# Softmax attentions of a transformer tower: TensorE, VectorE and ScalarE take the score units in rounds of two, and the value products begin one unit sooner

## The chip, the cores and the metric

The kernel runs on the 8 cores of one Trainium2 chip. The cores do not talk to each other: cores 0 to 3 (die 0) each compute a quarter of the tokens of batch 0, cores 4 to 7 (die 1) of batch 1, and all compute the shared parts again for themselves. The metric is the device time of the slowest core in microseconds (us).

## The reference

The input, 2 x 64 x 128 x 64, becomes 1,024 tokens of 64 features per batch; then four layers follow, each with an attention and a mixture of experts, every one on the normalised stream and added to it. The change concerns three attentions with a full softmax:

```
# layer 0: one head, 1024 x 1024 scores
x = nodes @ W;  A = softmax((x @ nodes.T) / 8);            out = A @ nodes
# layer 1: one head, with a relative bias
A = softmax(q @ k.T + rel_bias) * scale;                   out = layernorm((A @ v) @ proj_w + proj_b)
# layer 3: 8 heads; a core needs only its own 256 queries
A = softmax((q @ k.T) * SCALE) per head;                   out = (A @ v over all heads) @ Wout + bout
```

Layer 2's attention is linear and has a stage of its own. All arithmetic is float32.

## The kernel before, in words

`attention_stage` (L608) is called three times: "a0" and "a1" with 2 groups, "a3" with 4 groups (a pair of heads each). A group has UG = 4 **units**; a unit is 128 queries against 1,024 keys, so there are U = 8, 8 and 16 units. For each unit:

- TensorE computes the **scores** (L674; two products, which the profile shows as four instructions) into two of four PSUM banks, S_BANK, by turns.
- VectorE takes the row **maximum** (L779, then a small scaling L782; in a1 L769 and L773, with the bias added).
- ScalarE takes the **exponential** (L744) into one of two buffers `prob` and sums it.
- TensorE **transposes** the probabilities (L687; 16 instructions) into the one pair of banks T_BANK.
- VectorE copies the **first** half out of PSUM (L792) and ScalarE the **second** (L733), into `prob_t`.
- TensorE adds a quarter of the group's **value products** (L705; 4 products, 8 instructions). After four units ScalarE copies the sum, `a_o` (L752), TensorE makes the **output product** (L714; 4 instructions), VectorE scales it by the inverse sums (L822; L816 in a1), and GpSimd adds it to the stream (L841). In a1 VectorE adds it itself after a normalisation.

There is no planner: the order on each engine is written out by hand, as one loop over a step i, with semaphores between the engines. Step i holds, on TensorE: scores of unit i, transposes of i - 2, values of i - 6 (`i - UG - 2`), and the output product of group g at i = 11 + 4g. On ScalarE: second copy of i - 2, exponential of i, `a_o` of group g at 10 + 4g. On VectorE: maximum of i, first copy of i - 2, reciprocal, scaling of the output.

The waits that matter:

```
pe.wait_ge(p_ready.sem, p_ready(i - 1))      # scores i: exponential of i - 2 is done, banks free
pe.wait_ge(p_ready.sem, p_ready(u + 1))      # transposes u: exponential of u
pe.wait_ge(pt_first.sem, pt_first(u))        # transposes u: both copies of u - 1, there is one T_BANK pair
pe.wait_ge(pt_second.sem, pt_second(u))
act.wait_ge(p_turned.sem, p_turned(2 * u + 2))   # second copy u: transposes of u
act.wait_ge(maxed.sem, maxed(i + 1))             # exponential i: maximum of i
pe.wait_ge(pt_first.sem, pt_first(UG * (g + 1))) # first values of group g: all its units are copied
```

In a1 the scores of i wait for the biased logits of i - 2 instead of the exponential. `opening` makes the queries (and keys), and some small products ride along (`behind_scores`, `keep_even`, `keep_odd`); in front of the scores of unit 2 TensorE runs 5 filling products on idle data (L248, `keep_warm`). At the end of a stage more of these follow.

Of the kernel before, what the change touches and what calls it, by code (L numbers as in the profile page):

```python
# [28 lines left out]
P = 128  # L29
# [578 lines left out]
def attention_stage(tw, name, groups, QT, scale, query, keys, value, post, bias_strips, finish, out, beside=None,  # L608
# [25 lines left out]
    with ExitStack() as ctx:  # L634
# [12 lines left out]
        def parts(u):  # L647

            return u // UG, u % UG // QT, u % QT
# [1 line left out]
        def rows_of(half):  # L651
            return slice(D * half, D * half + D)

        @block.tensor
        def _(pe):
            tw.wait_turned(pe)
            opening.products(pe)
            for i in range(U + 2 * UG + 5):
                if i < U:
                    g, j, nt = parts(i)  # L660
                    if i == 2:
                        opening.wait_second(pe)
                        tw.keep_warm(T_BANK, filling)
                    if i >= 2:

                        if bias_strips is None:
                            pe.wait_ge(p_ready.sem, p_ready(i - 1))
                        else:
                            pe.wait_ge(biased.sem, biased(i - 1))
                    if i == 0:  # L670
                        opening.wait_first(pe)
                    for r in range(2):
                        row = slice(D * r, D * r + D)
                        mm = nc.tensor.matmul(ps[:, S_BANK + 2 * (i % 2) + r, :], query(g, j, nt)[row], keys[row, :],  # L674
                                              start=True, stop=True)
                    mm.then_inc(s_ready.sem, 1)
                    opening.behind_scores(pe, i)
                if 2 <= i < U + 2:
                    u = i - 2

                    pe.wait_ge(p_ready.sem, p_ready(u + 1))
                    if u >= 1:
                        pe.wait_ge(pt_first.sem, pt_first(u))
                        pe.wait_ge(pt_second.sem, pt_second(u))
                    for k in range(NT):
                        for half in range(2):
                            mm = nc.tensor.transpose(ps[:, T_BANK + half, k * D:(k + 1) * D],  # L687
                                                     prob[rows_of(half), u % 2, k * P:(k + 1) * P], tw.w("ident")[rows_of(half), rows_of(half)])
                            if k == NT - 1:
                                mm.then_inc(p_turned.sem, 1)  # L690
                g, s = divmod(i - UG - 2, UG)
                if 0 <= g < NG:


                    members = groups[g][0]
                    if s == 0:
                        pe.wait_ge(pt_first.sem, pt_first(UG * (g + 1)))
                        pe.wait_ge(pt_second.sem, pt_second(UG * (g + 1)))
                        if g >= 2:
                            pe.wait_ge(y_scaled.sem, y_scaled(g - 1))  # L700
                        else:
                            opening.wait_folded(pe, g)
                    for w in range(s * KPU, (s + 1) * KPU):
                        for j in range(2):
                            mm = nc.tensor.matmul(ps[64 * j:64 * j + 64, O_BANK + g % 2, 0:Q], value(members[j], 2 * (w % 4) + w // 4),  # L705
                                                  prob_t[:, g % 2, j, w, :], start=(w == 0), stop=(w == NT - 1))
                    if s == UG - 1:
                        mm.then_inc(o_ready.sem, 1)
                g, s = divmod(i - 2 * UG - 3, UG)
                if s == 0 and 0 <= g < NG:  # L710

                    pe.wait_ge(o_copied.sem, o_copied(g + 1))
                    for nt in range(QT):
                        mm = nc.tensor.matmul(ps[:, O_BANK + g % 2, nt * P:(nt + 1) * P],  # L714
                                              o_sb[:, g % 2, nt * P:(nt + 1) * P], post(g), start=True, stop=True)
                    mm.then_inc(y_ready.sem, 1)
            tw.keep_warm(S_BANK, warm)
            if behind:
                behind.keep_warm(pe, S_BANK)

        @block.scalar
        def _(act):
            opening.copies_even(act)
            for i in range(U + 2 * UG + 5):
                opening.keep_even(act, i)
                if 2 <= i < U + 2:
                    u = i - 2
                    g, j, nt = parts(u)

                    act.wait_ge(p_turned.sem, p_turned(2 * u + 2))  # L730
                    if g >= 2 and u % UG == 0:
                        act.wait_ge(o_ready.sem, o_ready(g - 1))
                    nc.scalar.copy(prob_t[:, g % 2, j, :, nt * P + D:(nt + 1) * P],  # L733
                                   ps[:, T_BANK + 1, :].rearrange("p (a b) -> p a b", a=NT)).then_inc(pt_second.sem, 1)
                if i < U:
                    g, j, nt = parts(i)

                    act.wait_ge(maxed.sem, maxed(i + 1))
                    if i >= 2:
                        act.wait_ge(p_turned.sem, p_turned(2 * (i - 1)))  # L740
                    source = ps[:, S_BANK + 2 * (i % 2):S_BANK + 2 * (i % 2) + 2, :].rearrange("p a b -> p (a b)")
                    if bias_strips is not None:
                        source = logits[:, i % 2, :]
                    nc.scalar.activation(prob[:, i % 2, :], source, ACT.Exp, bias=nmax[:, i:i + 1], scale=scale,  # L744
                                         accum_out=total[:, g, nt, j:j + 1]).then_inc(p_ready.sem, 1)
                g, s = divmod(i - 2 * UG - 2, UG)
                if s == 0 and 0 <= g < NG:

                    act.wait_ge(o_ready.sem, o_ready(g + 1))
                    if g >= 2:  # L750
                        act.wait_ge(y_ready.sem, y_ready(g - 1))
                    nc.scalar.copy(o_sb[:, g % 2, :], ps[:, O_BANK + g % 2, 0:Q]).then_inc(o_copied.sem, 1)  # L752

        @block.vector
        def _(dve):
            opening.copies_odd(dve)
            for i in range(U + 2 * UG + 5):
                if i < U:
                    g, j, nt = parts(i)
                    dve.wait_ge(s_ready.sem, s_ready(i + 1))  # L760
                    source = ps[:, S_BANK + 2 * (i % 2):S_BANK + 2 * (i % 2) + 2, :].rearrange("p a b -> p (a b)")
                    if bias_strips is not None:

                        qt = groups[g][1] + QT * j + nt
                        if i >= 2:
                            dve.wait_ge(p_ready.sem, p_ready(i - 1))
                        if i == 0:
                            dve.wait_ge(tw.strips_landed, 16)
                        nc.vector.tensor_tensor_reduce(  # L769
                            logits[:, i % 2, :], source, bias_strips[:, qt, :], 1.0, -3.0e38,  # L770
                            ALU.add, ALU.max, raw_max[:, i:i + 1]).then_inc(biased.sem, 1)
                        dve.wait_ge(biased.sem, biased(i + 1))
                        nc.vector.tensor_scalar(nmax[:, i:i + 1], raw_max[:, i:i + 1], -1.0, None, ALU.mult)\  # L773
                            .then_inc(maxed.sem, 1)
                    elif scale == 1.0:
                        nc.vector.tensor_reduce(nmax[:, i:i + 1], source, AX.X, ALU.max, negate=True)\
                            .then_inc(maxed.sem, 1)
                    else:
                        nc.vector.tensor_reduce(raw_max[:, i:i + 1], source, AX.X, ALU.max, negate=True)\  # L779
                            .then_inc(unscaled.sem, 1)  # L780
                        dve.wait_ge(unscaled.sem, unscaled(i + 1))
                        nc.vector.tensor_scalar(nmax[:, i:i + 1], raw_max[:, i:i + 1], scale, None, ALU.mult)\  # L782
                            .then_inc(maxed.sem, 1)
                opening.keep_odd(dve, i)
                if 2 <= i < U + 2:
                    u = i - 2
                    g, j, nt = parts(u)

                    dve.wait_ge(p_turned.sem, p_turned(2 * u + 1))
                    if g >= 2 and u % UG == 0:  # L790
                        dve.wait_ge(o_ready.sem, o_ready(g - 1))
                    nc.vector.tensor_copy(prob_t[:, g % 2, j, :, nt * P:nt * P + D],  # L792
                                          ps[:, T_BANK, :].rearrange("p (a b) -> p a b", a=NT)).then_inc(pt_first.sem, 1)
                g, s = divmod(i - UG - 1, UG)
                if s == 0 and 0 <= g < NG:

                    dve.wait_ge(p_ready.sem, p_ready(UG * (g + 1)))
                    nc.vector.reciprocal(inv[:, g], total[:, g]).then_inc(inv_ready.sem, 1)
                g, s = divmod(i - 2 * UG - 4, UG)
                if s == 0 and g == NG - 1 and following:  # L800

                    if n_add:
# [2205 lines left out]
```

## Time and profile before

| | |
|---|---|
| median of 3 runs | 363.83 us (363.28 to 364.37) |
| profiled execution | 363.0 us; its slowest core spans 361.2 us |
| spans of the 8 cores | 359.0 to 361.2 us; both dies 360.7 in the median |
| mean granted TensorE clock | 0.995 to 1.000 |
| TensorE matmuls busy | 325.2 us (90%) |
| VectorE busy | 210.5 us (58%) |
| ScalarE busy | 163.7 us (45%) |
| GpSimd busy | 52.1 us (14%) |

The three attentions take, from the first scores to the last output product, 26.0 us (25.16 to 51.18), 26.2 us (119.51 to 145.75) and 47.4 us (295.06 to 342.44), together some 100 us of the span. PE is TensorE's matmul side, PEld its weight loads, DVE VectorE, ACT ScalarE, POOL GpSimd. In a timeline a row gives the start, the duration, the engine, the line and the operation, how many of its kind were merged, and in brackets how long the engine was idle before it and what released it. Matmuls are pipelined, so the next group starts before the row of the one before ends; steps on TensorE are therefore read from start to start.

### The profile page before, as it was taken

What the parts mean: (1) busy time and instruction counts of PE and PEld (TensorE: products, weight loads), DVE (VectorE), ACT (ScalarE), POOL (GpSimd) and SP (SyncE); (2) the same over time, 40 slices, a digit from 0 to 9 for tenths busy, and PEclk for the clock granted to TensorE, in tenths of its full rate; (3) what the DMA queues carried; (4) which work ended last, traced back from release to release, by engine and by line L of the source; (5) the groups of instructions that cost most, each with busy time, mean ns of one, the idle gap of its engine ahead of it and who ended that gap; (6) DMA issues with size and microseconds to landing.
All of it is one profiled execution on the core that took longest, in us unless ns stands there. A gap on an engine that the chain in (4) does not pass through costs nothing.

```text
span 361.2 us, 6139 instructions; the slowest of 8 cores (359.0 to 361.2 us)
## 1 busy us (share of the span) xinstructions
PE 325.2 (90%) x2410; PEld 187.7 (52%) x2410; DVE 210.5 (58%) x606; ACT 163.7 (45%) x299; POOL 52.1 (14%) x77
## 2 busy tenths in 40 slices
PE   5888898999998989789899999999998898999996
PEld 4744564223224445443566756666753464565653
DVE  2058736566675784856573746647445269778252
ACT  1117735133311783241466566566464128767311
POOL 0020032000002020420521122322220020001220
PEclk9999999999999999989999999999999999999999
DMA  7994000499980000000000000000000000000000
GB/s 167 238 241 167 2 1 2 117 190 234 323 297 5 2 0 2 2 1 0 3 0 2 1 2 1 2 0 2 0 3 0 0 2 0 2 2 3 0 3 7
DMA packets 6617, 18.27 MB, mean 51 GB/s; under 512 B 1342, under 2 KB 3774, under 8 KB 6076
## 3 DMA queue, kind: packets, MB, share of 16 engines
q1 hardware_dynamic: 6588, 17.87, 19.2%
q8 instruction: 19, 0.31, 0.3%
q14 instruction: 10, 0.08, 0.1%
HBM read 17.54 MB, written 0.33 MB: 49 GB/s over the span
## 4 chain that ended last, share of the span: by engine, by line
PE 58%; DVE 23%; POOL 6%; ACT 4%; issue 3%; DMA 2%; SPq 1%; DVEq 0%; POOLq 0%
PE ps L1477 8%; PE ps L705 7%; POOL ln_rstd L446 6%; PE ps L674 6%; PE ps L1736 4%; PE ps L248 4%; DVE a_raw_max L779 3%; PE ps L687 3%; DVE ln_moments L430 3%; DMA series<-in_x 2%; PE ps L2530 2%; DVE a_prob_t L792 2%; PE ps L2538 2%; PE ps L1846 2%; PE ps L1570 2%
## 5 line engine op out<-in xcount | busy, mean ns | idle before, releaser
L248 PE MATMUL ps<-idle 128*128 128x512 f32 x198 | 60.1, 429 | 2.9 <-DVE ln_moments L430 1.6
L446 POOL TENSOR_TENSOR ln_rstd<-ln_widened,minus_half 128x4 f32<-128x4 f32 (+1 forms) x31 | 31.9, 1037 | 183.9 <-DVE ln_widened L439 183.9
L248 PEld LDWEIGHTS ps<-idle 128*128 128x128 f32 x198 | 35.6, 193 | 15.9 <-DVE ln_moments L430 4.7
L779 DVE TENSOR_REDUCE a_raw_max<-ps 128x1 f32<-128x1024 f32 x24 | 29.3, 1220 | 9.7 <-PE ps L674 9.7
L687 PEld LDWEIGHTS ps<-w_full,a_prob 64*128 64x128 f32 x512 | 20.2, 138 | 24.1 <-issue 23.4
L705 PE MATMUL ps<-a_prob_t,xn 128*64 128x256 f32 x256 | 32.7, 388 | 0.0
L744 ACT ACTIVATE a_prob<-ps,a_nmax 128x1024 f32<-128x1024 f32 x24 | 26.8, 1115 | 8.9 <-DVE a_nmax L782 8.8
L1503 ACT ACTIVATE x_silus<-ps 128x1024 f32<-128x1024 f32 x16 | 16.1, 1021 | 27.0 <-PE ps L1477 27.0
L1778 DVE TENSOR_TENSOR x_hid<-x_silus,ps 128x1024 f32<-128x1024 f32 x16 | 19.5, 1221 | 14.2 <-issue 12.6
L674 PE MATMUL ps<-xt,a_q 64*128 64x512 f32 x96 | 26.8, 637 | 0.7 <-ACT a_prob L744 0.5
L687 PE MATMUL ps<-w_full,a_prob 64*128 64x64 f32 x512 | 22.1, 225 | 5.9 <-DVE a_prob_t L792 5.2
L792 DVE COPY a_prob_t<-ps 128x512 f32<-128x512 f32 x32 | 21.9, 684 | 5.1 <-PE ps L687 5.1
L733 ACT COPY a_prob_t<-ps 128x512 f32<-128x512 f32 x32 | 18.7, 585 | 13.4 <-PE ps L687 13.4
L705 PEld LDWEIGHTS ps<-a_prob_t,xn 128*64 128x64 f32 x256 | 16.1, 136 | 7.8 <-DVE a_prob_t L792 0.7
L1477 PE MATMUL ps<-xt,early 64*128 64x512 f32 x64 | 17.6, 636 | 0.5 <-ACT x_silus L1503 0.5
L1736 PE MATMUL ps<-x_hid,w_full 128*64 128x512 f32 x64 | 17.3, 618 | 0.4 <-DVE x_hid L1778 0.4
L1477 PE MATMUL ps<-x_xs,early 64*128 64x512 f32 x64 | 16.9, 605 | 0.0
L841 POOL TENSOR_TENSOR h<-h,a_y 128x128 f32<-128x128 f32 x12 | 5.5, 457 | 65.0 <-DVE a_y L822 64.5
L1912 DVE TENSOR_TENSOR xp_hid<-xp_a,ps 128x1024 f32<-128x1024 f32 x7 | 8.5, 1220 | 10.1 <-PE ps L1831 10.1
L430 DVE BATCH_NORM_STATS2 ln_moments<-ps 128x6 f32<-128x128 f32 x32 | 7.8, 287 | 8.9 <-PE ps L2515 4.6
L2307 ACT ACTIVATE xt<-ps,w_full 128x256 f32<-128x256 f32 x12 | 6.8, 564 | 13.8 <-PE ps L2403 13.6
L1477 PEld LDWEIGHTS ps<-xt,early 64*128 64x128 f32 x64 | 4.9, 185 | 12.1 <-ACT x_silus L1503 10.0
(253 smaller groups left out, 539.0 us busy)
## 6 DMA issues: line engine op xcount, KB each, us to landing
bias_strips<-in_toeplitz SPq DMA_DIRECT2D x1, 4096.0 KB, 24.4
x_rows<-spread_rows SPq DMA_DIRECT2D x26, 128.0 KB, 5.4
w_full<-in_full SPq DMA_DIRECT2D x1, 2109.0 KB, 19.9
early<-in_early SPq DMA_DIRECT2D x2, 1028.0 KB, 13.3
mid<-in_mid SPq DMA_DIRECT2D x2, 866.0 KB, 10.6
series<-in_x SPq DMA_DIRECT2D x4, 256.0 KB, 7.9
series<-in_x SPq DMA_DIRECT2D x2, 320.0 KB, 6.2
qk_rows<-in_qk SPq DMA_DIRECT2D x1, 512.0 KB, 25.0
```

Source lines behind the costliest of these rows:

```text
L248: self.nc.tensor.matmul(self.ps[:, bank, :], self.idle[:, 0:P], self.idle[:, :], start=True, stop=True)
L446: pool.tensor_tensor(self.rstd[:, t], self.widened[:, t], self.tw.minus_half[:, t], ALU.pow)\
L674: mm = nc.tensor.matmul(ps[:, S_BANK + 2 * (i % 2) + r, :], query(g, j, nt)[row], keys[row, :], start=True, stop=True)
L687: mm = nc.tensor.transpose(ps[:, T_BANK + half, k * D:(k + 1) * D], prob[rows_of(half), u % 2, k * P:(k + 1) * P], tw.w("ident")[rows_of(h ...
L705: mm = nc.tensor.matmul(ps[64 * j:64 * j + 64, O_BANK + g % 2, 0:Q], value(members[j], 2 * (w % 4) + w // 4), prob_t[:, g % 2, j, w, :], s ...
L733: nc.scalar.copy(prob_t[:, g % 2, j, :, nt * P + D:(nt + 1) * P], ps[:, T_BANK + 1, :].rearrange("p (a b) -> p a b", a=NT)).then_inc(pt_se ...
L744: nc.scalar.activation(prob[:, i % 2, :], source, ACT.Exp, bias=nmax[:, i:i + 1], scale=scale, accum_out=total[:, g, nt, j:j + 1]).then_in ...
L779: nc.vector.tensor_reduce(raw_max[:, i:i + 1], source, AX.X, ALU.max, negate=True)\
L792: nc.vector.tensor_copy(prob_t[:, g % 2, j, :, nt * P:nt * P + D], ps[:, T_BANK, :].rearrange("p (a b) -> p a b", a=NT)).then_inc(pt_first ...
L1477: mm = nc.tensor.matmul(tw.ps[:, bank + r, :], tw.early[row, first:first + H0], tokens[row, :], start=True, stop=True)
L1736: mm = nc.tensor.matmul(ps[D * r:D * r + D, Y, :], tw.w("l0_w3")[:, e * D:(e + 1) * D], hid[:, e % 2, r * BANK:(r + 1) * BANK], start=(e = ...
L1778: nc.vector.tensor_tensor(hid[:, e % 2, :], silus[:, e % ups.buffers, :], tw_banks(tw, ups.second_bank(e)), ALU.mult)\
```

## The change

The loop of each engine now runs over rounds of two units (i = 0, 2, 4, ...), with the pieces as functions. The instructions and their waits are the same; their order within each engine is not:

- TensorE, round i: transposes of i - 2, scores of i, transposes of i - 1, scores of i + 1; then the output product, if one is due (group g at i = 10 + 4g); then the values of units i - 5 and i - 4. The 5 filling products stand ahead of round 2 as a whole.
- ScalarE: second copies of i - 2 and i - 1, exponentials of i and i + 1, then `a_o` (group g at i = 8 + 4g).
- VectorE: first copy of i - 2, maximum of i, first copy of i - 1, maximum of i + 1, then the reciprocal (i = 6 + 4g) and the output scaling (i = 10 + 4g).

```
-            for i in range(U + 2 * UG + 5):
-                if i < U:            # scores i
...
-                if 2 <= i < U + 2:   # transposes of i - 2
...
-                g, s = divmod(i - UG - 2, UG)       # values
...
-                g, s = divmod(i - 2 * UG - 3, UG)   # output product
...
+        last_round = U + UG + 2
...
+            for i in range(0, last_round + 1, 2):      # TensorE
+                if i == 2:
+                    opening.wait_second(pe)
+                    tw.keep_warm(T_BANK, filling)
+                for n in (i, i + 1):
+                    if 2 <= n < U + 2:
+                        turn(n - 2)
+                    if n < U:
+                        scores(n)
+                g, s = divmod(i - 2 * UG - 2, UG)
+                if s == 0 and 0 <= g < NG:
+                    outputs(g)
+                for n in (i - UG - 1, i - UG):
+                    if 0 <= n < U:
+                        values(n)
...
+            for i in range(0, last_round + 1, 2):      # ScalarE
+                for n in (i, i + 1):
+                    if 2 <= n < U + 2:
+                        second_copy(n - 2)
+                for n in (i, i + 1):
+                    opening.keep_even(act, n)
+                    if n < U:
+                        exponentials(n)
+                g, s = divmod(i - 2 * UG, UG)           # a_o
...
+            for i in range(0, last_round + 1, 2):      # VectorE
+                for n in (i, i + 1):
+                    if 2 <= n < U + 2:
+                        first_copy(n - 2)
+                    if n < U:
+                        maximum(n)
+                    opening.keep_odd(dve, n)
+                g, s = divmod(i - UG - 2, UG)           # reciprocal
...
+                g, s = divmod(i - 2 * UG - 2, UG)       # scaling of the output
```

## Rows read from the trace of the kernel before

**Rows 1.** Windows: stretch, its length, busy us of PE, PEld, DVE, ACT, POOL; clock, DMA, GB/s.

```profile
156.00:160.00 4.00, 4.00 (x17) 1.79 (x18) 3.56 (x43) 1.56 (x4) 0.00 (x0) 0.57 0.01 2
...
309.00:334.00 25.00, 25.00 (x267) 14.45 (x268) 19.16 (x33) 17.50 (x31) 0.91 (x2) 1.00 0.01 2
...
345.00:361.00 16.00, 11.90 (x59) 6.56 (x58) 6.06 (x31) 3.56 (x10) 1.50 (x4) 1.00 0.02 5
```

**Rows 2.** Chain that ended last, in order of time, third attention: start, us, what.

```profile
311.51 1.01 PE ps L705 x8
...
313.58 0.49 PE ps L687 x16
...
339.45 0.64 PE ps L714 x4
```

**Rows 3.** Timeline of the first attention, units 0 to 4.

```profile
27.78 1.11 ACT L744 ACTIVATE a_prob<-ps,a_nmax 128x1024 f32<-128x1024 f32 x1 [2.37 <-DVE a_nmax L782]
...
29.04 1.13 PE L674 MATMUL ps<-xt,a_q 64*128 64x512 f32 x4 [0.53 <-ACT a_prob L744]
...
30.00 0.66 PE L687 MATMUL ps<-w_full,a_prob 64*128 64x64 f32 x16
...
30.21 1.23 DVE L779 TENSOR_REDUCE a_raw_max<-ps 128x1 f32<-128x1024 f32 x1 [1.15 <-PE ps L674]
...
31.54 0.68 DVE L792 COPY a_prob_t<-ps 128x512 f32<-128x512 f32 x1
31.66 1.12 ACT L744 ACTIVATE a_prob<-ps,a_nmax 128x1024 f32<-128x1024 f32 x1 [0.35 <-DVE a_nmax L782]
32.14 1.22 DVE L779 TENSOR_REDUCE a_raw_max<-ps 128x1 f32<-128x1024 f32 x1
...
32.33 0.72 PE L687 MATMUL ps<-w_full,a_prob 64*128 64x64 f32 x16 [0.75 <-DVE a_prob_t L792]
...
32.92 1.13 PE L674 MATMUL ps<-xt,a_q 64*128 64x512 f32 x4
33.08 0.58 ACT L733 COPY a_prob_t<-ps 128x512 f32<-128x512 f32 x1 [0.21 <-PE ps L687]
```

**Rows 4.** Timeline of the third attention: its opening, and later values and ScalarE.

```profile
296.73 1.13 PE L674 MATMUL ps<-xt,a_q 64*128 64x512 f32 x4
...
297.79 1.42 PE L248 MATMUL ps<-idle 128*128 128x512 f32 x5
...
299.14 1.13 PE L674 MATMUL ps<-xt,a_q 64*128 64x512 f32 x4
...
299.35 1.11 ACT L744 ACTIVATE a_prob<-ps,a_nmax 128x1024 f32<-128x1024 f32 x1 [0.22 <-DVE a_nmax L782]
...
311.44 1.08 PE L705 MATMUL ps<-a_prob_t,xn 128*64 128x256 f32 x8
...
320.20 1.11 ACT L744 ACTIVATE a_prob<-ps,a_nmax 128x1024 f32<-128x1024 f32 x1 [0.35 <-DVE a_nmax L782]
...
321.31 0.36 ACT L752 COPY a_o<-ps 128x256 f32<-128x256 f32 x1
```

**Rows 5.** Timeline: ends of the first, second and third attention.

```profile
51.18 0.71 PE L714 MATMUL ps<-w_full,a_o 128*128 128x128 f32 x4 [0.47 <-ACT a_o L752]
...
122.14 1.15 ACT L744 ACTIVATE a_prob<-a_logits,a_nmax 128x1024 f32<-128x1024 f32 x1 [0.94 <-DVE a_nmax L773]
...
142.68 0.71 PE L714 MATMUL ps<-op_post,a_o 128*128 128x128 f32 x4
...
148.35 0.48 DVE L816 TENSOR_TENSOR a_out<-ps,a_inv 128x128 f32<-128x128 f32 x2
...
340.02 1.95 PE L705 MATMUL ps<-a_prob_t,xn 128*64 128x256 f32 x16
...
342.01 0.37 ACT L752 COPY a_o<-ps 128x256 f32<-128x256 f32 x1 [3.88 <-PE ps L705]
...
342.44 0.71 PE L714 MATMUL ps<-op_post,a_o 128*128 128x128 f32 x4 [0.47 <-ACT a_o L752]
```

More of the change, by code:

```diff
@@ new lines, in scores @@
+            def scores(i):
+                g, j, nt = parts(i)
+                if i >= 2:
+                    if bias_strips is None:
+                        pe.wait_ge(p_ready.sem, p_ready(i - 1))
+                    else:
+                        pe.wait_ge(biased.sem, biased(i - 1))
+                if i == 0:
+                    opening.wait_first(pe)
+                for r in range(2):
+                    row = slice(D * r, D * r + D)
+                    mm = nc.tensor.matmul(ps[:, S_BANK + 2 * (i % 2) + r, :], query(g, j, nt)[row], keys[row, :],
+                                          start=True, stop=True)
+                mm.then_inc(s_ready.sem, 1)
+                opening.behind_scores(pe, i)
@@ new lines, in turn @@
+            def turn(u):
+                pe.wait_ge(p_ready.sem, p_ready(u + 1))
+                if u >= 1:
+                    pe.wait_ge(pt_first.sem, pt_first(u))
+                    pe.wait_ge(pt_second.sem, pt_second(u))
+                for k in range(NT):
+                    for half in range(2):
+                        mm = nc.tensor.transpose(ps[:, T_BANK + half, k * D:(k + 1) * D],
+                                                 prob[rows_of(half), u % 2, k * P:(k + 1) * P], tw.w("ident")[rows_of(half), rows_of(half)])
+                        if k == NT - 1:
+                            mm.then_inc(p_turned.sem, 1)
@@ new lines, in values @@
+            def values(n):
+                g, s = divmod(n, UG)
+                members = groups[g][0]
+                if s == 0:
+                    pe.wait_ge(pt_first.sem, pt_first(UG * (g + 1)))
+                    pe.wait_ge(pt_second.sem, pt_second(UG * (g + 1)))
+                    if g >= 2:
+                        pe.wait_ge(y_scaled.sem, y_scaled(g - 1))
+                    else:
+                        opening.wait_folded(pe, g)
+                for w in range(s * KPU, (s + 1) * KPU):
+                    for j in range(2):
+                        mm = nc.tensor.matmul(ps[64 * j:64 * j + 64, O_BANK + g % 2, 0:Q], value(members[j], 2 * (w % 4) + w // 4),
+                                              prob_t[:, g % 2, j, w, :], start=(w == 0), stop=(w == NT - 1))
+                if s == UG - 1:
+                    mm.then_inc(o_ready.sem, 1)
@@ L723, in _ @@
             opening.copies_even(act)
[L724 to L746, printed above, removed]
@@ L756, in _ @@
             opening.copies_odd(dve)
[L757 to L794, printed above, removed]
```

104 lines of the change are left out of this document (55 added, 49 removed).

## The prediction, made before the changed kernel was run

> **What bounds the kernel now.** I read the table of windows first, to see which stages keep TensorE full: from 309 to 334 us, inside the third attention, it is busy 25.00 of 25.00 us at full clock [rows 1]. The chain in order of time says what a unit costs there: value products 1.01 us, scores 1.06 (from 312.52 to 313.58), transposes 0.49, and round again, 2.56 us a unit, all of it TensorE [rows 2]. Before the value products begin the timeline shows another bound. The maxima of two units start at 30.21 and 32.14, 1.93 us apart, and VectorE does nothing between but the maximum (its next instruction 1.33 later, at 31.54) and the first copy (0.60 until the next maximum) [rows 3]. So two regimes: 1.93 us a unit by VectorE in the first units, 2.56 by TensorE afterwards, then a tail of value products alone. The attentions' TensorE work hardly changes; what counts is the order.
>
> **Lags**, each from two rows. Exponential start to the matmul that waits for it: 27.78 to 29.04, 1.26. Scores to the transposes behind them: 29.04 to 30.00, 0.96; to the maximum: 29.04 to 30.21, 1.17. Maximum to its exponential: 30.21 to 31.66, 1.45 (the small scaling lies between). First copy 0.68, then 0.11 to the transposes at 32.33; those began just after a wait, and the scores follow 0.59 later, against 0.49 for transposes whose weights were loaded behind scores. Transposes to the copies: 32.33 to 33.08, 0.75; the second copy takes 0.58 [rows 2, 3]. Exponential start to the next ScalarE instruction: 320.20 to 321.31, 1.11 [rows 4]. End of a ScalarE copy to the matmul it frees: 342.01 + 0.37 to 342.44, 0.06; I take 0.08 because transposes load weights first [rows 5].
>
> **The change, part by part.** Nothing is added or removed: the same 16 transposes, 4 score and 8 value instructions a unit, no DMA, no queue of SP or GpSimd moved. Three things move.
>
> *1. Scores behind transposes; exponentials behind two second copies.* Call a round's units a and b: TensorE has T(a) S(a) T(b) S(b) with T two units back; ScalarE has copy(a) copy(b) exp(a) exp(b); VectorE copy, max, copy, max. There is one pair of transpose banks, so T(b) needs ScalarE's copy(a); this copy is queued behind exp(b) of the round before, and that exponential needs the round's last maximum. This closes a loop: max(b) to exp(b) 1.45, to the next copy(a) 1.11, copy and release 0.58 + 0.08, T(b) to S(b) 0.60, to max(b) 1.17: **4.99 us a round**, whatever TensorE has to do. Before, the same two units took 3.86 in the first regime. Queued behind the waiting T(b) are S(b) and the round's value products, and VectorE's second maximum waits for S(b).
>
> *2. Value products in pairs at the round's end.* In steady state TensorE alone needs T(a) 0.60 (it stands behind values or a wait), S(a) 0.96, T(b) 0.49, S(b) then V, the values of two units 1.89 (1.01 for eight instructions and 0.87 for eight more, sixteen being busy 1.95 us and eight 1.08; a hundredth for rounding) [rows 2, 4, 5]. Scores ahead of 128-row weights are in the trace only ahead of filling products, 296.73 to 297.79, 1.06 [rows 4]; I take this. Sum 5.00 a round, against 2 x 2.56 = 5.12: a gain of 0.12 if nothing waits. But V V now stands between S(b) and the next T(a), so a late T(b) pushes everything: a round lasts (T(b) after T(a)) + 0.60 + 1.06 + 1.89. The unknown step from scores to values lies between 0.96, as ahead of transposes, and 1.06; the small gap of T(a) between 0.49 and 0.60.
>
> *3. One unit sooner, outputs earlier.* Values of unit 0 come in round 4, so fewer are left for the tail, and the first group's output product stands ahead of three units' values. The copy a_o of L752 now stands behind exp(b), ahead of copy(a): 0.37 more in the loop every second round.
>
> *The third attention, by these lags.* T(0) starts at 299.14, where the scores of unit 2 start now (behind the filling), with exp(1) at 299.35 [rows 4]. Round 2: S(2) 299.74, its maximum 300.91; T(1) waits for exp(1) + 1.11 + 0.58 + 0.08 = 301.12, S(3) 301.72, maxima 300.91 and 302.89, exponentials 302.46 (behind copy(1)) and 304.34. Round 4: T(2) waits for exp(2), 302.46 + 1.26 = 303.72, so 4.58 after T(0); VectorE is idle meanwhile. T(3) = 304.34 + 1.77 = 306.11, S(5) 306.71, maximum of unit 5 at 307.88 (4.99 after that of unit 3), its exponential 309.33; the one unit of values runs from 307.77 to 308.79, where T(4) starts: 5.07. Round 6: T(5) = 309.33 + 1.77 = 311.10, that is 2.31 behind T(4), and 2.31 + 0.60 + 1.06 + 1.89 = 5.86. Round 8: T(6) is now so late that exp(7), 314.32, frees T(7) before TensorE reaches it: 5.00. Round 10: the maximum of unit 9 cannot start before 3.70 behind T(6), its exponential is at 319.80, and a_o follows it: T(9) = 319.80 + 1.11 + 0.37 + 0.66 = 321.94, 2.29 behind T(8); with the output product's 0.64, 6.48. Round 12 is again 5.00, round 14 again 6.48. From T(14): T(15) waits for VectorE's copy (0.72 + 0.68 + 0.11 = 1.51), its 0.64, values 1.89, output 0.64, 24 value instructions to the a_o copy 1.99 + 0.87, 0.43 to the last output: 7.97. Sum 4.58 + 5.07 + 5.86 + 5.00 + 6.48 + 5.00 + 6.48 + 7.97 = 46.44, against 342.44 - 299.14 = 43.30 now [rows 5]: **+3.14**.
>
> *The first attention*: T(0) at 29.04, exp(1) at 29.11 (27.78 + 1.33). Worked in the same way its rounds are 4.48 (exponential of unit 2 at 32.26), 5.12 and 5.86; then, with no more scores, 4.04 to the first output product (1.51 + 0.64 + 1.89) and 3.93 from there to the last (0.64 + 2.86 + 0.43): 52.47, against 51.18 now: **+1.29** [rows 3, 5].
>
> *The second*: exp(0) at 122.14 takes 1.15, so T(0) is at 123.43; 4.48 + 5.12 + 5.86 + 4.04 and some 0.15 for its longer exponentials give the first output product at 143.08 against 142.68. What ends this stage is VectorE's chain on group 0, which keeps it from reading the second output product until 148.35; that product would now start at 147.0 and be readable by 147.8 (0.75 later, as for the transposes), still ahead of 148.35 + 0.40. So **+0.40** [rows 5].
>
> Total +4.83 us. The profiled execution took 363.0 (span 361.2 and 1.8 around), giving 367.8; the runs' median, 363.83, lies 0.8 above it, and with the same sum gives **368.7**, my number. Nothing between the attentions is tied to an absolute time that could absorb it.
>
> *Two rules of the skill.* The transposes behind scores start 0.96 after them and are followed at 0.49; those after a wait at 0.59 [rows 2, 3]. The Trainium skill, "TensorE: Matmul & The Clock Gate" (Engine queue depths; Part 3, The mechanism), says that a weight load is pulled ahead of running matmuls if the row groups don't conflict; value products use all rows, so the first transposes behind them lose this. This speaks against the new order, in which ten rounds begin behind values. With 0.49 there the total would be about +3.7, with 0.59 it is the one above; the trace agrees with the rule. The same page of the Trainium skill calls ScalarE and VectorE strict first-in first-out, which is what makes the loop: by it +4.8, with an exponential free to pass the copies -4.5, as in the rival below. In the trace every ScalarE row stands in program order.
>
> **The rivals.**
>
> *Faster: TensorE stays the bound.* If copy(a) were done within 1.56 us of T(a) in every round, the loop would never show. Then rounds of 3.86 (VectorE), 4.13, five of 5.00, two outputs 1.28 and 7.97: 42.24, -1.06 in the third; -1.18 in the first; -2.2 in the second, whose first output comes at 140.5. Total -4.5: **359.3**. It decides if exp(b) starts at least 0.2 us before the next T(a). For it: TensorE is at 25.00 of 25.00 [rows 1]. Against: max(b) cannot start before 3.70 after T(a) (0.60 + 1.17 + 1.33 + 0.60), so its exponential starts at 5.15, with the next T(a) at 5.00. Chance 0.10.
>
> *No change: the loop costs only where values are absent.* Rounds 2 and 4 as I have them, all later ones 5.00: +0.6, +0.4, -0.5, together +0.5: **364.3**. For: TensorE's fixed work in these rounds is as long as the loop. Against: the a_o copy in the loop, and the late maximum of round 4. Chance 0.10.
>
> *Slower still: the clock falls.* The new rounds 2 and 4 leave TensorE some 0.8 us idle in front of each T(a), busy about three quarters. From 156 to 160 us the clock granted was 0.57, near the 1.2 GHz level; one such stretch costs up to 4 x 0.43 = 1.7 us, three 5.2: **373.9**. Against: from 345 to 361 TensorE is busy 11.90 of 16 us, as little, at 1.00 [rows 1]. Chance 0.07.
>
> **How the numbers follow.** The forecast has 0.73. Its own range: with both unknown steps at their low ends (0.10 and 0.11 over ten rounds) the sum falls by 2.1, and as much late release at the other side (0.1 at each of some 13 waits) adds 1.3: 366.5 to 370.2. The whole range, 365.0 to 371.0, takes in a part of the milder case. A measurement tells about 0.3% (1.1 us) from no change. Faster 0.10, the first rival; same 0.11, the second and a hundredth from the forecast's low end; slower 0.79.
>
> **What would show it.** Right: maxima of every second unit about 5.0 us apart in the first rounds of each attention; a ScalarE idle time ahead of the exponentials and TensorE idle ahead of T(b), released by the second copy L733 or its successor; T(a) in rounds 10 and 14 about 6.5 apart; last output product of the third attention 46.4 us behind its first transposes. Wrong: TensorE without gaps from the first values on (the faster rival), or rounds of 5.0 throughout (no change), or a granted clock under 0.9 in an attention.

## The result, and the profile after

The time of the changed kernel stands to that of the kernel before as **1.0091 [1.0074, 1.0109]**: slower by about 3.3 us. Its executions lie between 366.9 and 368.1 us, median 367.45. (In most executions of the experiments some cores ran at a lower granted clock throughout and took 4% or more longer; ratios leave such executions out, and spans and stage lengths are those of the other cores.) The prediction said 368.7 in a range of 365.0 to 371.0.

The profiled execution took 367.45 us; the page begins:

```profile
span 365.7 us, 6139 instructions; the slowest of 8 cores (363.2 to 365.7 us)
PE 324.4 (89%) x2410; PEld 186.3 (51%) x2410; DVE 212.9 (58%) x606; ACT 161.9 (44%) x299; POOL 52.0 (14%) x77
```

TensorE is busy 324.4 us against 325.2 before: the same work, in a longer span. Most of the increase stands in the attentions. From the first scores to the last output product, in us:

| | first | second | third |
|---|---|---|---|
| before | 26.02 | 26.24 (first output product at 23.17) | 47.38 |
| after | 27.09 | 27.24 (23.31) | 49.83 |
| difference | +1.07 | +0.14, by the first output product | +2.45 |

In the second attention the last output product comes a whole microsecond later and that costs nothing, because VectorE's chain on the first group ends that stage, as the prediction said. So the first output product counts there. Sum: +3.66. The median span of a core over all executions rose from 360.5 to 364.2, +3.7. The span of the profiled core rose by more, by 4.5 us, and the rest of it has another cause: from the first output product of the second attention to the first scores of the third it took 153.48 us against 152.38 before, with a granted clock of 0.60 and 0.55 in the two halves of 156 to 164 us, where the core before had 0.57 in the first half alone. On a core without such a stretch this part takes 150.94 us in both kernels, so it is not the new order that lengthens it.

The loop that the prediction described is in the chain that ended last, in order of time (start, us, what), in the third attention:

```profile
306.38 1.21 ACT a_prob L758 x2
307.58 0.48 ACT a_prob_t L746
308.06 0.14 issue
308.20 0.71 PE ps L686 x16
308.91 0.93 PE ps L673 x4
...
309.87 1.23 DVE a_raw_max L803
...
311.12 0.16 DVE a_nmax L806
...
311.31 1.20 ACT a_prob L758 x2
```

In [rows 2] all the work of this stretch was TensorE's. Now the chain goes round three engines: exponential of unit b, ScalarE's copy behind it, transposes of the next b, its scores, its maximum, its exponential. From exponential to exponential it takes 311.31 - 306.38 = 4.93 us, for two units. The timeline of the same stretch and of a round with an output product has the waits in brackets:

```profile
310.77 0.71 PE L686 MATMUL ps<-w_full,a_prob 64*128 64x64 f32 x16
311.31 1.11 ACT L758 ACTIVATE a_prob<-ps,a_nmax 128x1024 f32<-128x1024 f32 x1 [0.67 <-DVE a_nmax L806]
312.41 0.57 ACT L746 COPY a_prob_t<-ps 128x512 f32<-128x512 f32 x1
313.13 0.71 PE L686 MATMUL ps<-w_full,a_prob 64*128 64x64 f32 x16 [0.74 <-ACT a_prob_t L746]
313.65 1.11 PE L673 MATMUL ps<-xt,a_q 64*128 64x512 f32 x4
314.69 1.95 PE L704 MATMUL ps<-a_prob_t,xn 128*64 128x256 f32 x16
316.57 0.71 PE L686 MATMUL ps<-w_full,a_prob 64*128 64x64 f32 x16
...
321.54 0.71 PE L686 MATMUL ps<-w_full,a_prob 64*128 64x64 f32 x16
322.72 0.36 ACT L775 COPY a_o<-ps 128x256 f32<-128x256 f32 x1
322.97 0.60 ACT L746 COPY a_prob_t<-ps 128x512 f32<-128x512 f32 x1
323.71 0.71 PE L686 MATMUL ps<-w_full,a_prob 64*128 64x64 f32 x16 [0.54 <-ACT a_prob_t L746]
...
327.78 0.71 PE L686 MATMUL ps<-w_full,a_prob 64*128 64x64 f32 x16
```

The round from 310.77 to 316.57 is the first with two units of values. It lasts 5.80 us, because T(b) stands waiting until 313.13, released by ScalarE's second copy, and everything else of the round comes behind it: scores, then values at 314.69. The round from 321.54 to 327.78 also holds `a_o` in front of the copy, and lasts 6.24 with its output product.

The waits of TensorE's matmuls by line (line, releaser: us in total, times, longest), first of the kernel before, then of the kernel after:

```profile
PE ps L687 <- DVE a_prob_t L792: 5.2, 13, 0.8
```

```profile
PE ps L686 <- ACT a_prob_t L746: 6.7, 11, 0.9
```

Before, VectorE's first copy released the late transposes; ScalarE's second copy released none. Now it is the releaser in 11 cases and 6.7 us. The exponential L758 (3.0 us, 4 times) and VectorE's first copy L815 (2.5 us, 3 times) release the other late transposes. The windows (columns as in [rows 1]) tell that the clock has no part in the attention's loss:

```profile
297.15:309.70 12.55, 10.48 (x110) 5.25 (x109) 10.67 (x16) 7.84 (x15) 0.46 (x1) 1.00 0.00 0
309.70:337.00 27.30, 25.48 (x282) 13.89 (x280) 21.02 (x34) 18.30 (x33) 0.91 (x2) 1.00 0.01 2
```

TensorE is 1.82 us idle in the second of these, where the stretch from 309 to 334 before had no gap [rows 1], and the granted clock is 1.00 in both. The rows that answer to the ends in [rows 3] and [rows 5], first transposes and last output of the first attention, then the second attention, then the end of the third:

```profile
28.80 0.72 PE L686 MATMUL ps<-w_full,a_prob 64*128 64x64 f32 x16 [0.53 <-ACT a_prob L758]
...
52.02 0.71 PE L713 MATMUL ps<-w_full,a_o 128*128 128x128 f32 x4 [0.47 <-ACT a_o L775]
...
122.98 1.15 ACT L758 ACTIVATE a_prob<-a_logits,a_nmax 128x1024 f32<-128x1024 f32 x1 [0.94 <-DVE a_nmax L797]
...
143.67 0.71 PE L713 MATMUL ps<-op_post,a_o 128*128 128x128 f32 x4
...
149.33 0.48 DVE L847 TENSOR_TENSOR a_out<-ps,a_inv 128x128 f32<-128x128 f32 x2
...
346.98 0.71 PE L713 MATMUL ps<-op_post,a_o 128*128 128x128 f32 x4 [0.47 <-ACT a_o L775]
```

### The profile page after: what moved, and what is told of

Same layout as the page of the kernel before. It is cut to its first block, busy times and chain, and to the rows that moved or that the text cites. A ratio compares the mean times of both kernels' runs of the same rounds, so it can differ in the third digit from the quotient of the medians.

```text
span 365.7 us, 6139 instructions; the slowest of 8 cores (363.2 to 365.7 us)
## 1 busy us (share of the span) xinstructions
PE 324.4 (89%) x2410; PEld 186.3 (51%) x2410; DVE 212.9 (58%) x606; ACT 161.9 (44%) x299; POOL 52.0 (14%) x77
## 4 chain that ended last, share of the span: by engine, by line
PE 59%; DVE 22%; ACT 8%; POOL 6%; issue 4%; DMA 1%; DVEq 0%
PE ps L1508 8%; PE ps L704 6%; POOL ln_rstd L446 5%; PE ps L673 5%; PE ps L1767 4%; PE ps L248 4%; DVE a_raw_max L803 4%; PE ps L686 4%; DVE ln_moments L430 3%; ACT a_prob L758 3%; PE ps L2561 2%; PE ps L1601 2%; PE ps L2569 2%; PE ps L335 2%; PE ps L1877 2%
## 5 line engine op out<-in xcount | busy, mean ns | idle before, releaser
L686 PEld LDWEIGHTS ps<-w_full,a_prob 64*128 64x128 f32 x512 | 18.9, 138 | 29.7 <-ACT a_prob L758 25.4
L758 ACT ACTIVATE a_prob<-ps,a_nmax 128x1024 f32<-128x1024 f32 x24 | 26.8, 1116 | 12.0 <-DVE a_nmax L806 11.9
L704 PE MATMUL ps<-a_prob_t,xn 128*64 128x256 f32 x256 | 31.2, 385 | 0.0
L815 DVE COPY a_prob_t<-ps 128x512 f32<-128x512 f32 x32 | 22.1, 690 | 12.1 <-PE ps L686 11.5
```

## The experiments

A ratio stands only where there is one with an interval. Differences to the kernel before, in us; the second attention by its first output product. Each stage length is that of a core with a granted clock of 1.00 in this stage; such cores agree within some 0.03 us. The median spans are rougher, as they hold what the clock and the start of the first attention do on each core.

| | first | second | third | sum | median span |
|---|---|---|---|---|---|
| after | +1.07 | +0.14 | +2.45 | +3.7 | +3.7 |
| e1 scores together | +1.10 | +0.26 | +0.43 | +1.8 | +2.6 |
| e2 ScalarE by unit | +2.06 | +1.11 | +3.62 | +6.8 | +6.8 |
| e3 values between | +1.23 | +1.21 | +1.52 | +4.0 | +4.0 |
| e5 transposes first | +1.72 | +1.66 | +1.75 | +5.1 | +5.2 |
| e4 sooner alone | +1.87 | +1.87 | +5.89 | +9.6 | +10.2 |
| e6 output sooner | 0.00 | -0.86 | +0.64 | -0.2 | -0.2 |
| e7 old opening | -0.01 | -0.85 | -0.12 | -1.0 | -1.3 |
| e8 filled turn | -0.01 | -0.85 | +0.05 | -0.8 | -0.9 |
| e9 longer link | +1.36 | +0.51 | +2.90 | +4.8 | +4.9 |

T(a), S(a) and so on are the transposes and scores in a round of units a and b, V values, O the output product; V0, T6, c1, O1 belong to unit (or group) 0, 6, 1.

**e1: both scores ahead of T(b)**, an edit of the kernel after.

```
-                for n in (i, i + 1):
-                    if 2 <= n < U + 2:
-                        turn(n - 2)
+                if 2 <= i < U + 2:
+                    turn(i - 2)
+                for n in (i, i + 1):
                     if n < U:
                         scores(n)
+                if 2 <= i + 1 < U + 2:
+                    turn(i - 1)
```

> The changed kernel with one thing moved on TensorE: in each round the scores of the second unit stand ahead of the second transposes (T(a) S(a) S(b) T(b)), so that they no longer wait for ScalarE's copy of the first. My theory (what costs is that T(b) is released late by the copy that stands behind the exponential, and that S(b) and the values are queued behind it): the first rounds stay at about 5.0 us, because a second loop through T(b), the first copy and the maximum is as long; the rounds with values fall from 5.80 to about 5.25 and from 6.24 to about 5.6. In all -2.4 us against the changed kernel, about +1.2 us (+0.3%) against the kernel before. Rival, that the loss lies only in the first two rounds, before any values: no gain, still +0.9%.

The round that had lasted 5.80 us, on TensorE:

```profile
311.08 0.71 PE L686 MATMUL ps<-w_full,a_prob 64*128 64x64 f32 x16
311.63 2.11 PE L673 MATMUL ps<-xt,a_q 64*128 64x512 f32 x8
...
314.16 1.95 PE L704 MATMUL ps<-a_prob_t,xn 128*64 128x256 f32 x16
316.04 0.71 PE L686 MATMUL ps<-w_full,a_prob 64*128 64x64 f32 x16
```

It is 4.96 long with no wait, and the two rounds with an output 5.59 and 5.60 instead of 6.24 and 6.25. The third attention gives back 2.0 of its 2.45 us. So in its rounds with values the cost is the late T(b) with scores and values queued behind it, which refutes the rival for the third attention. Round 2, without values, now lasts 4.90 instead of 4.50, and round 4, with the values of one unit, 4.95 instead of 5.01.

The first two attentions gave back nothing where some 0.5 each was expected. The gain is there too, but two losses of the edit itself eat it up. In the first attention round 6 falls from 5.80 to 4.96, as in the third. But T(1) now stands behind the scores of units 2 and 3; copy(1) and the exponential of unit 2 behind it come later by as much, and round 2 lasts 4.80 instead of 4.39. And T(7) waits 1.38 us for copy(6), which stands behind the exponential of unit 7, so that it takes 4.61 us instead of 4.06 from T(6) to the first output product. The edit therefore doesn't tell how much of the loss of these two attentions lies in the opening.

This order also met the clock. Ahead of T(2) of the third attention TensorE is idle 1.81 us, on core 4 as on core 0. Behind this gap the clock fell on core 4, while core 0 was granted 1.00 from 300 to 310 us. The gap on core 4, and its window (columns as in [rows 1]):

```profile
304.74 0.71 PE L686 MATMUL ps<-w_full,a_prob 64*128 64x64 f32 x16 [1.81 <-ACT a_prob L760]
...
300.00:310.00 10.00, 7.41 (x82) 4.06 (x80) 7.33 (x13) 5.80 (x11) 0.46 (x1) 0.83 0.00 0
```

The third attention of core 4 took 49.12 us and not the 47.81 of the table. Of the six cores that count here five lost 1.3 to 1.5 us in this way, each in one of its attentions. In the kernel after no core did: its third attention takes 49.82 to 49.84 us on all eight.

**e2: ScalarE unit by unit**, an edit of the kernel after: copy(a), exp(a), copy(b), exp(b).

```
-                for n in (i, i + 1):
                     if 2 <= n < U + 2:
                         second_copy(n - 2)
-                for n in (i, i + 1):
                     opening.keep_even(act, n)
```

> The changed kernel with ScalarE back in the old order, copy(a), exponential(a), copy(b), exponential(b). My theory: the exponential of a round's first unit comes up to 0.6 us sooner, but the link that closes the loop, copy(a) behind the exponential(b) of the round before, is the same in both orders; so rounds stay at 4.9 to 5.0 and 5.8 us and the time within 0.5 us of the changed kernel, +0.9% against the kernel before. Rival, that the exponentials lose because they stand behind two copies: the rounds of the opening fall by 0.5 us each and the time by 1.5 to 3 us, to +0.1 to +0.5%.

Both theories missed: 3.1 us slower than the kernel after. ScalarE's copies and the values that wait for them:

```profile
310.15 1.11 ACT L758 ACTIVATE a_prob<-ps,a_nmax 128x1024 f32<-128x1024 f32 x1 [1.24 <-DVE a_nmax L805]
311.25 0.58 ACT L746 COPY a_prob_t<-ps 128x512 f32<-128x512 f32 x1
311.93 1.08 PE L704 MATMUL ps<-a_prob_t,xn 128*64 128x256 f32 x8 [1.25 <-issue]
```

The first values of a group need the group's last copy, which is a copy(b). It now stands behind exp(a), and TensorE waits until 311.93 where the copy ends at 311.83. The same happens at 322.86 for the next group. The opening loses as well: T(2) starts at 307.04, 1.30 us idle for copy(1), which now stands behind the exponential of unit 2, and round 2 lasts 4.95 us instead of 4.50. Two copies ahead of two exponentials are therefore not a cost of the new order: with values one unit sooner it needs them.

**e3: values between the units**, an edit of the kernel after: T(a) S(a) V T(b) S(b) V.

```
+                if 0 <= i - UG - 1 < U:
+                    values(i - UG - 1)
                 if 2 <= i + 1 < U + 2:
                     turn(i - 1)
...
-                for n in (i - UG - 1, i - UG):
-                    if 0 <= n < U:
-                        values(n)
+                if 0 <= i - UG < U:
+                    values(i - UG)
```

> The changed kernel with the pair of value products parted again: T(a) S(a) V T(b) S(b) V; nothing else moved. My theory: a unit's values of 1.0 us now lie where TensorE waited for ScalarE's copy ahead of T(b), so the rounds with values are 5.0 us instead of 5.80, and 5.65 to 5.85 instead of 6.24; the first two rounds stay at 4.5 and 5.0. In all -3.4 us against the changed kernel, so +0.2 us against the kernel before (within 0.3%). Rival, that the loop sets the rounds wherever the values stand: no gain, +0.9%.

The same round again:

```profile
310.72 0.71 PE L686 MATMUL ps<-w_full,a_prob 64*128 64x64 f32 x16
...
313.29 0.71 PE L686 MATMUL ps<-w_full,a_prob 64*128 64x64 f32 x16
...
315.86 0.71 PE L686 MATMUL ps<-w_full,a_prob 64*128 64x64 f32 x16
```

T(b) follows 2.57 behind T(a), after a unit's values (from 312.27), and does not wait: 5.14 instead of 5.80. The direction in the third attention is as expected, the size is half (-0.93 against after, 1.8 expected). An unhindered round is 5.14 here and 4.97 in the kernel after (316.57 to 321.54), so the pairing of values saves 0.17 us a round, which e3 gives up. The second attention became 1.07 worse than after, and more than that is lost behind its last scores: from T(6) to the first output product it takes 5.76 us instead of 4.06. T(7), at 141.72, waits 0.69 for ScalarE's copy of unit 6, and the values behind it, at 143.18, wait 0.74 for VectorE's copy of unit 7, because the unit of values that filled this time now stands ahead of T(7).

**e5: transposes ahead of scores, without pairs**, an edit of the kernel before: T(i-2) stands ahead of S(i) (with the filling products ahead of both), the first copy ahead of the maximum, all else in steps of one unit.

```
             for i in range(U + 2 * UG + 5):
+                if 2 <= i < U + 2:   # transposes of i - 2, moved up
...
                 if i < U:            # scores of i
...
-                if 2 <= i < U + 2:
```

> The kernel before, unit by unit, values where they were, with only this taken from the change: on TensorE the transposes of unit i - 2 stand ahead of the scores of unit i, and on VectorE the first copy ahead of the maximum. My theory: the same loop closes without any rounds of two (exponential, next second copy behind it, transposes, scores, maximum: 4.9 us for two units), so the opening units come at 2.45 us instead of 1.93, and each attention loses 0.5 to 1.0 us there; with values between, 2.5 us a unit as before. In all +1.9 us (+0.5%). Rival, that only the pairs of two do harm: within 0.3% of the kernel before.

The exponentials of every second unit, from the timeline of the third attention:

```profile
306.24 1.11 ACT L744 ACTIVATE a_prob<-ps,a_nmax 128x1024 f32<-128x1024 f32 x1 [0.34 <-DVE a_nmax L791]
...
311.18 1.11 ACT L744 ACTIVATE a_prob<-ps,a_nmax 128x1024 f32<-128x1024 f32 x1 [0.34 <-DVE a_nmax L791]
```

4.94 us for two units in the opening, as in the kernel after (4.93), against 3.86 before [rows 3]. Each attention loses 1.7, more than the 0.5 to 1.0 I expected. So the loss in the opening needs no pairs: transposes ahead of scores and the first copy ahead of the maximum, moved together here, are enough. Once the values run, a unit takes 2.57 us.

**e4: values, `a_o` and output product one step sooner**, an edit of the kernel before.

```
-                g, s = divmod(i - UG - 2, UG)         # values
+                g, s = divmod(i - UG - 1, UG)
-                g, s = divmod(i - 2 * UG - 3, UG)     # output product
+                g, s = divmod(i - 2 * UG - 2, UG)
-                g, s = divmod(i - 2 * UG - 2, UG)     # a_o
+                g, s = divmod(i - 2 * UG - 1, UG)
```

> The kernel before with only the values (with output product and a_o) one step sooner, unit by unit. My theory: the first values then wait for VectorE's first copy of unit 3, which stands behind the maximum of unit 5, while the scores of unit 6 stand behind them; about 0.9 us lost in each attention, +2.7 us in all (ratio 1.007). Rival, that a sooner start shortens the tail of values: -0.9 us in each attention, ratio 0.993.

A loss as expected, but 9.6 instead of 2.7. VectorE and TensorE around the first values:

```profile
310.06 0.68 DVE L792 COPY a_prob_t<-ps 128x512 f32<-128x512 f32 x1
...
310.80 1.08 PE L705 MATMUL ps<-a_prob_t,xn 128*64 128x256 f32 x8 [1.16 <-DVE a_prob_t L792]
...
312.99 1.23 DVE L779 TENSOR_REDUCE a_raw_max<-ps 128x1 f32<-128x1024 f32 x1 [2.16 <-PE ps L674]
```

The copy that the values wait for stands behind a maximum (from 308.74), the next scores stand behind the values (at 311.81), and VectorE is idle for 2.16 us. This recurs at each of the third attention's four groups, where the values wait 5.2 us in all; I had priced it once per attention. In steps of one unit the sooner start alone costs more than the whole change.

**e6: only `a_o` and the output product sooner**, an edit of the kernel before: the last two of the three changes of e4.

> The kernel before, with only the output product (and its a_o copy) one step sooner, so that it stands ahead of the values of unit 5 and not behind them; order and time of all else unchanged. My theory: worth 0.87 us in the second attention alone, where VectorE's chain on the first group's output ends the stage (first output product at 22.3 instead of 23.17 after the first scores); nothing in the others, where the last output product ends them. In all -0.9 us, ratio 0.9976. Rival, that the earlier output product costs TensorE or ScalarE a wait: 0 to +1 us.

```profile
147.31 0.48 DVE L816 TENSOR_TENSOR a_out<-ps,a_inv 128x128 f32<-128x128 f32 x2
...
332.54 0.71 PE L687 MATMUL ps<-w_full,a_prob 64*128 64x64 f32 x16 [0.66 <-DVE a_prob_t L792]
```

The first row is the end of VectorE's chain in the second attention, which ends the stage: 27.98 behind the first scores against 28.84 before, sooner by the 0.86 us that the output product gained. The third, not expected, loses 0.64: the output product no longer lies in front of T14, and TensorE waits there 0.66 for a copy of VectorE. In all -0.2 where -0.9 was expected; the ratio is 0.9997 [0.9960, 1.0034].

**e7: old opening, then rounds** T(a) S(a) S(b) T(b) V [O] V, an edit of the kernel after: single steps for the first 8 units, and values of i - 6 and i - 5.

```
+            for i in range(OPENED):          # OPENED = 2 * UG
...
+                scores(i)
+                if i >= 2:
+                    turn(i - 2)
+                if i >= UG + 2:
+                    values(i - UG - 2)
+            for i in range(OPENED, last_round + 1, 2):
...
+                    turn(i - 2)
...
+                    scores(i)
+                    scores(i + 1)
+                    turn(i - 1)
+                if i - UG - 2 < U:
+                    values(i - UG - 2)
...
+                    outputs(g)
+                if i - UG - 1 < U:
+                    values(i - UG - 1)
```

> Both parts of the change where the loop does not bind. The first eight units of each attention in the order of the kernel before (unit by unit, scores ahead of transposes); from there rounds of two as T(a) S(a) S(b) T(b) V V, values of units i - 6 and i - 5 and the output product between them, so one unit sooner than before. My theory: the first attention keeps its 26.02 us from first scores to last output product; the second's first output product comes at 22.3 instead of 23.17 and the stage ends 0.87 earlier with it; the third's rounds last 4.95 and 5.6 instead of 5.13 and 5.77, 46.5 instead of 47.38. In all -1.7 us, ratio 0.995 to the kernel before. Rival, that rounds of two lose by themselves: +1 us or more.

The turn from steps to rounds:

```profile
311.56 0.71 PE L687 MATMUL ps<-w_full,a_prob 64*128 64x64 f32 x16 [0.66 <-DVE a_prob_t L831]
...
316.35 0.71 PE L687 MATMUL ps<-w_full,a_prob 64*128 64x64 f32 x16
...
322.07 0.71 PE L687 MATMUL ps<-w_full,a_prob 64*128 64x64 f32 x16
```

The opening losses are gone, and rounds of 4.79 and (with output) 5.72 us beat two steps of 2.56 [rows 2]. In the third attention a wait of 0.66 at the turn takes most of this back: -0.12 where I expected -0.9. The ratio to the kernel before is 0.9988 [0.9957, 1.0019]: clearly ahead of the kernel after, and by span 1.3 us ahead of the kernel before, but the runs don't settle the latter.

**e8: e7 with a unit of values ahead of that wait.**

```
+                ahead = more and i == OPENED
+                if ahead:
+                    values(i - UG - 2)
                 if i < U + 2:
                     turn(i - 2)
```

> The mixed kernel (old order for eight units, then rounds of two with S(b) ahead of T(b)) with one thing moved: in the third attention the values of unit 2 stand ahead of the transposes of unit 6, where TensorE now idles 0.7 us for VectorE's first copy of unit 5. My theory: 0.5 us less in the third attention (46.75 instead of 47.26), the others unchanged, -1.8 us in all, ratio 0.995. Rival, that VectorE's maxima are then late and the gain is given back in the next round: no change, ratio 0.9988 as before.

```profile
311.95 1.23 DVE L822 TENSOR_REDUCE a_raw_max<-ps 128x1 f32<-128x1024 f32 x1 [0.24 <-PE ps L674]
...
315.06 0.71 PE L687 MATMUL ps<-w_full,a_prob 64*128 64x64 f32 x16 [0.80 <-ACT a_prob L773]
```

The first wait is filled (the transposes now start at 310.27), but the maximum starts 19.94 behind the first scores instead of 19.78, its exponential at 313.79, and the values that stood ahead of the next T(a) in e7 are used up: a second wait, of 0.80, appears there. The third attention is 0.17 slower than in e7, so the gain is given back, as the rival had it, and a little more. The ratio is 0.9983 [0.9962, 1.0004].

**e9: one more small copy in ScalarE's link**, an edit of the kernel after.

```
                     if n < U:
                         exponentials(n)
+                if i < U:
+                    nc.scalar.copy(spare[:, i:i + 1], tw.minus_half[:, 0:1])
```

> The changed kernel with one ScalarE instruction of a single column (some 0.2 us long, 0.1 to 0.2 from start to start) added behind the exponential of each round's second unit, that is, in the link that I hold to close the loop; its result is not used. ScalarE is busy less than half the time. My theory: each instruction lengthens every round that the loop sets by its whole step d: three rounds in the first and second attention, five in the third (not the rounds of 4.97 between), 11 d in all, +1.1 to +2.2 us against the changed kernel, and the maxima of the opening rounds come 4.93 + d apart. Rival, that TensorE's own work or VectorE sets the rounds: nothing, below 0.3 us.

```profile
300.91 0.18 ACT L771 COPY a_spare<-minus_half 128x1 f32<-128x1 f32 x1
300.99 0.59 ACT L747 COPY a_prob_t<-ps 128x512 f32<-128x512 f32 x1
...
304.83 1.11 ACT L759 ACTIVATE a_prob<-ps,a_nmax 128x1024 f32<-128x1024 f32 x1 [0.67 <-DVE a_nmax L809]
...
309.86 1.11 ACT L759 ACTIVATE a_prob<-ps,a_nmax 128x1024 f32<-128x1024 f32 x1 [0.67 <-DVE a_nmax L809]
```

The copy delays the next ScalarE instruction by 0.08 us (300.91 to 300.99), and the loop grew from 4.93 to 5.03. ScalarE is idle 0.67 us ahead of each of these exponentials and still passes the delay on in full, which shows that the copy behind the exponential is a link of the loop. The three attentions grew by 0.29 + 0.37 + 0.45 = 1.1 us, the low end of the 1.1 to 2.2 expected: some 0.1 for each of the eleven rounds. The ratio is 1.0117 [1.0087, 1.0148].

## Why the prediction was right, and which of its terms were off

Its mechanism held, and most terms within some hundredths.

*The loop: 4.99 predicted, 4.93 measured.* Maximum to exponential 1.44 (1.45 said); exponential to the next copy 1.10 (1.11); copy and release 0.57 + 0.15 (0.58 + 0.08); transposes to scores 0.52 (0.60); scores to maximum 1.15 (1.17). That it bounds the opening is shown from two sides: e5 builds it from the kernel before (4.94), e9 lengthens one link and the loop follows. e1 shows the other half: a late T(b) costs the first round with two units of values its 0.8 us only because scores and values stand behind it.

*The step of TensorE that was mis-sized: transposes to scores.* I took 0.60 for T(a) in every round, from the one row behind a wait. Behind values it is 0.55 (310.77 to 311.32), behind a wait for ScalarE's copy 0.52 (313.13 to 313.65), behind scores 0.49 ([rows 3], 30.00 to 30.49). The scores to values step, bounded from 0.96 to 1.06, is 1.04 (313.65 to 314.69), near the value chosen. The trace agrees with the rule of the Trainium skill, "TensorE: Matmul & The Clock Gate" (Part 3, The mechanism), that weight loads are pulled ahead where the row groups don't conflict: behind scores the transposes' first loads start 0.26 us ahead of them (313.15 and 313.41, kernel before), behind values together with them (310.77). But it is worth 0.06 us and not the 0.11 I put there. That the sum came out near the +3.7 given for a step of 0.49 is chance: the step was 0.55, and the rest came from the other terms.

*The other mis-sized term: `a_o` in the loop, 0.37 said, 0.25 measured* (322.72 to 322.97). I had added its whole duration; a ScalarE instruction starts before the one ahead of it ends. With the step above this takes 0.24 us from round 10 (T(9), at 323.71, comes 2.17 behind T(8), not 2.29, and the rest of the round is 4.07, not 4.19) and 0.23 from round 14.

*The third attention: +3.14 said, +2.42 measured* between the first transposes and the last output. Predicted rounds against measured: 4.58, 5.07, 5.86, 5.00, 6.48, 5.00, 6.48, 7.97 against 4.50, 5.01, 5.80, 4.97, 6.24, 4.97, 6.25, 7.98. The two rounds with output hold 0.47 of the 0.72 us of difference. The claim that only the first round with values is caught late, and the next are not, held: 5.80, then 4.97.

*The first: +1.29 said, +1.08 measured* (28.80 to 52.02, 23.22). *The second: +0.40 said, +0.15 measured* (122.98 to 143.67 is 20.69, against 20.54 before); VectorE's chain, 26.35 behind the first exponential, follows it and not the last output product. I had added 0.15 for longer exponentials on a sum whose rounds were already too long.

*The rivals.* That TensorE stays the bound fails at the condition it named: at the first late round T(a) starts at 310.77 and exp(b) at 311.31, 0.54 too late where 0.2 ahead was needed. That the loop costs only where values are absent fails in round 6 (5.80) and in rounds 10 and 14. That the clock falls did not happen: it was granted at 1.00 throughout the attentions. But the danger was real, as e1 shows with an order that leaves a gap of 1.81 us where the kernel after has 0.87.

Terms together: +4.83 said, +3.65 measured by the same three ends. The over-estimate is the sum of small steps most of which were taken at their long end; the release of the transposes by ScalarE's copy, 0.15 for my 0.08, went the other way. (By its own terms the forecast's range runs from 366.6 to 370.0, not from 366.5 to 370.2; nothing hangs on it.)

## What to carry to other kernels

When an order of instructions is changed, write down the loops that it closes through single buffers and in-order queues, add their start-to-start steps, and set the sum against the work of the busiest engine; a full engine doesn't protect its kernel from a loop as long as its own round. What counts of a late wait is what is queued behind it: moving the second scores across the second transposes (e1) gave back 2.0 of 2.45 us in the third attention, and nothing in the two short ones, where the same move made two other waits longer; and starting a product one step sooner than its operand is safely there (e4) cost 9.6. Price each stage and each group by itself, since the same edit gained 0.86 us in one attention and lost 0.64 in another (e6).

## What the runs showed of the hardware that I had not expected

- ScalarE instructions with no wait between them follow faster than their durations: a copy of 0.58 is followed after 0.48, one of 0.36 after 0.25, one of 0.18 after 0.08 (e9). Start-to-start steps are shorter than the rows by 0.10 or 0.11 each time.
- Behind one and the same gap of 1.81 us on TensorE (e1, third attention) the granted clock fell on core 4, to 0.80 from 305 to 307 us and 0.50 from 307 to 309, and stayed at 1.00 on core 0. One such fall cost 1.3 us (49.12 against 47.81).
- Transposes released by a ScalarE copy start 0.15 after its end (312.41 + 0.57 to 313.13), an output product 0.06 after it [rows 5].
- Two units' values side by side save most of 0.17 us of TensorE time against the same values apart (rounds of 4.97 in the kernel after and 5.14 in e3), without a different instruction: sixteen value instructions are followed after 1.88 us (314.69 to 316.57), eight after 1.02 (314.84 to 315.86 in e3).
